# Top-32 attention: two heads per pass on 32-row array tiles, with GpSimd masking each second head

## The edit

A unit is now two heads of one group of 128 queries (16 units, two to a group). TensorE computes both heads of a unit from separate 32-row slices of the operands, without zero padding; the mask term comes from 32-row tiles as well. One PSUM round of 1024 columns holds 512 of each head. VectorE masks the first head of a unit in place, in four pieces of 1024 columns; GpSimd masks the second head with a comparison and a multiplication, adds it to the first, and in each second unit also adds the unit before. The check of exactness is made once for both heads, from four counts. The top-32 steps are interleaved with single candidate searches in place of mask pieces. Three unit slots of scores replace three tile slots, three half-row exponential buffers replace two whole rows, and the sum buffer is gone. The loop over batches is unrolled in the program text.

The diff is cut to the new code of the parts that matter; what it replaces is printed above.

```diff
+        s = st.sb("s", [P, 3, 2, S2])
+        e = st.sb("e", [P, 3, HALF])
         cand, rest = st.sb("cand", [P, 2, CAND]), st.sb("rest", [P, CAND])
+        top, top8 = st.sb("top", [P, 2, 2, K_TOP]), st.sb("top8", [P, 8])
+        ntop, reach = st.sb("ntop", [P, 2, 2]), st.sb("reach", [P, 4])
...
+        def key_round(b, n):
+            return b * (KR + FH * SC) + n
+        def round_of(u, n):
+            return u // FH * (KR + FH * SC) + KR + u % FH * SC + n
+        def e_half(u, x, half):
+            return e[:, (4 * u + 2 * x + half) % 3, :]
+        def slot(u, x):
+            return s[:, u % 3, x, :]
+        def quarter(c):
+            return slice(c * QUART, (c + 1) * QUART)
+        def e_quarter(u, x, c):
+            return e_half(u, x, c // 2)[:, c % 2 * QUART:(c % 2 + 1) * QUART]
         with nc.Block() as block:
...
+                def keep(u, n):
+                    pool.wait_ge(e_ready, 4 * u + 2 + (4 - GQ + n) // 2 + 1)
+                    sb = slot(u, 1)[:, quarter(4 - GQ + n)]
+                    nc.gpsimd.tensor_scalar(sb, sb, top[:, u % 2, 1, K_TOP - 1:K_TOP], None, ALU.is_ge
+                                            ).then_inc(b_kept, 1)
+                def weigh(u, n):
+                    pool.wait_ge(b_kept, GQ * u + n + 1)
+                    sb = slot(u, 1)[:, quarter(4 - GQ + n)]
+                    nc.gpsimd.tensor_tensor(sb, sb, e_quarter(u, 1, 4 - GQ + n), ALU.mult).then_inc(b_masked, 1)
+                def add(u, c):
+                    pool.wait_ge(masked, 4 * u + c + 1)
+                    if c < 2 * DVE_B:
+                        pool.wait_ge(b_split, 2 * DVE_B * u + c + 1)
+                    else:
+                        pool.wait_ge(b_masked, GQ * u + c - 2 * DVE_B + 1)
+                    sa = slot(u, 0)[:, quarter(c)]
+                    nc.gpsimd.tensor_tensor(sa, sa, slot(u, 1)[:, quarter(c)], ALU.add).then_inc(added, 1)
+                for u in range(UNITS):
+                    if u % 2:
+                        for c in range(4):
+                            pool.wait_ge(masked, 4 * u + c + 1)
+                            sa = slot(u, 0)[:, quarter(c)]
+                            nc.gpsimd.tensor_tensor(sa, sa, slot(u - 1, 0)[:, quarter(c)], ALU.add).then_inc(joined, 1)
+                        pool.wait_ge(joined, 4 * (u // 2) + 4)
+                    pool.wait_ge(sound, u + 1)
+                    if GQ:
+                        keep(u, 0)
+                        for n in range(1, GQ):
+                            keep(u, n)
+                            weigh(u, n - 1)
+                            if not DVE_B and n >= 2:
+                                add(u, n - 2)
+                        weigh(u, GQ - 1)
+                    for c in range(0 if DVE_B else 2, 4):
+                        add(u, c)
+                    pool.wait_ge(added, 4 * u + 4)
             @block.tensor
             def _(pe):
...
+                def scores(u, rounds):
+                    b, q, p = u // FH, u // 2 % TPB, u % 2
+                    for n in rounds:
+                        r = round_of(u, n)
+                        if u % FH == 0 and n == 0:
+                            pe.wait_ge(w_free, r)
+                            pe.wait_ge(q_done, b + 1)
+                            pe.wait_ge(picked, b + 1)
+                        else:
+                            pe.wait_ge(w_free, r - 1)
+                        for x in range(2):
+                            h = H4[2 * p + x]
+                            nc.tensor.matmul(work[:, r % 2, x, :], pick[h, n, :], hide[h, :], start=True, stop=False)
+                        for x in range(2):
+                            h = H4[2 * p + x]
+                            ins = nc.tensor.matmul(work[:, r % 2, x, :], qT[h, q * P:(q + 1) * P],
+                                                   kT[h, n * BANK:(n + 1) * BANK], start=False, stop=True)
+                        ins.then_inc(w_ready, 1)
+                def attend(g, steps):
+                    u = 2 * g + 1
                     for t in steps:
+                        use = g * TU + t
                         if t < TU:
+                            pe.wait_ge(added, 4 * u + t // 2 + 1)
+                            if use >= 2:
+                                pe.wait_ge(turn_free, use - 1)
                             for k in range(4):
                                 ins = nc.tensor.transpose(turn[:, t % 2, k * P:(k + 1) * P],
+                                                          slot(u, 0)[:, (4 * t + k) * P:(4 * t + k + 1) * P], m.ident[:])
                             ins.then_inc(turn_ready, 1)
+                        if t == 1:
+                            pe.wait_ge(ctx_landed, g // TPB * 16 + 16)
+                            if g:
+                                pe.wait_ge(cc_ready, g)
                         if t >= 1:
+                            pe.wait_ge(turn_free, use)
                             for k in range(4):
+                                n = 4 * (t - 1) + k
                                 ins = nc.tensor.matmul(acc[:, 0:DV], pT[:, (t - 1) % 2, k * P:(k + 1) * P],
...
+                def candidates(u, x, parts):
+                    for c in parts:
+                        if c % (PARTS // SC) == 0:
+                            dve.wait_ge(w_free, round_of(u, c // (PARTS // SC)) + 1)
                             dve.sem_inc(passed, 1)
+                        ins = v.max(cand[:, x, 8 * c:8 * c + 8], slot(u, x)[:, c * W:(c + 1) * W])
+                        if c == PARTS - 1:
+                            ins.then_inc(cands, 1)
+                def threshold(u, x, k):
+                    tile = 2 * u + x
+                    octet = top[:, u % 2, x, k // 2 * 8:k // 2 * 8 + 8]
+                    if k == 0:
+                        dve.wait_ge(cands, tile + 1)
+                    else:
+                        dve.wait_ge(chain, tile * (2 * ROUNDS - 2) + k)
+                    if k == 2 * ROUNDS - 2 and u >= 2:
+                        if x == 0:
+                            dve.wait_ge(masked, 4 * (u - 1))
+                        else:
+                            if DVE_B < 2:
+                                dve.wait_ge(b_masked, (4 - 2 * DVE_B) * (u - 1))
+                            if DVE_B:
+                                dve.wait_ge(b_split, 2 * DVE_B * (u - 1))
+                    dve.sem_inc(passed, 1)
+                    if k == 1:
+                        v.tensor_scalar(ntop[:, u % 2, x:x + 1], octet[:, 0:1], -1.0, None, ALU.mult)
+                    src = cand[:, x] if k < 2 else rest[:]
+                    if k % 2 == 0:
+                        ins = v.max(octet, src)
...
+                def counts(u, x, k):
+                    least = top[:, u % 2, x, K_TOP - 1:K_TOP]
+                    dve.wait_ge(top_ready, 2 * u + x + 1)
                     if k:
+                        dve.wait_ge(checked, u * (A_LINKS + B_LINKS) + x * A_LINKS + 1)
+                    src = cand[:, x, :] if k == 0 else cand[:, x, :].rearrange("p (c k) -> p c k", k=8)[:, :, 7]
+                    out = rest[:] if k == 0 else rest[:, 0:PARTS]
...
+                def check(u, k):
+                    dve.wait_ge(checked, u * (A_LINKS + B_LINKS) + A_LINKS + k)
+                    if k == 2:
+                        ins = v.tensor_reduce(total[:, 0:1], reach[:], X, ALU.add)
                     elif k == 3:
+                        ins = v.tensor_scalar(fail[:, 0:1], total[:, 0:1], 2 * K_TOP + 0.5, None, ALU.is_ge)
                     elif k == 4:
+                        ins = v.transpose(failT[:], fail[:])
                     elif k == 5:
                         for j in range(4):
+                            ins = v.tensor_reduce(four[0:1, j:j + 1], failT[32 * j:32 * j + 1, :], X, ALU.max)
                     else:
+                        ins = v.tensor_reduce(failed[:, 0:1], four[0:1, :], X, ALU.max)
                     ins.then_inc(checked, 1)
...
+                def mask(u, c):
+                    dve.wait_ge(e_ready, 4 * u + c // 2 + 1)
+                    sa = slot(u, 0)[:, quarter(c)]
+                    v.scalar_tensor_tensor(out=sa, in0=sa, scalar=top[:, u % 2, 0, K_TOP - 1:K_TOP],
+                                           in1=e_quarter(u, 0, c), op0=ALU.is_ge, op1=ALU.mult).then_inc(masked, 1)
...
+                for u in range(UNITS):
+                    b = u // FH
+                    candidates(u, 0, range(early, PARTS))
+                    if u % FH == FH - 1 and b + 1 < B:
+                        dve.wait_ge(w_ready, round_of(u, SC - 1) + 1)
+                        picks(b + 1)
+                    at = 0
+                    for k in range(2 * ROUNDS - 1 + A_LINKS):
+                        if k < 2 * ROUNDS - 1:
+                            threshold(u, 0, k)
+                        else:
+                            counts(u, 0, k - (2 * ROUNDS - 1))
```

(182 more changed lines are left out.)

347 lines of the change are left out of this document (92 added, 255 removed).

## What the kernel has to compute

```python
scores = jnp.einsum('bthd,bghd->bhtg', Q, K) / np.sqrt(DH)       # 4 x 4 x 256 x 4096
scores = jnp.where(vision_mask[:, None, None, :], scores, -jnp.inf)
topv, topi = jax.lax.top_k(scores, K_TOP)                        # K_TOP = 32
probs = jax.nn.softmax(topv, axis=-1)
attn = jnp.zeros_like(scores).at[bi, hi, ti, topi].set(probs)
attn_mean = attn.mean(axis=1)
c_t = jnp.einsum('btg,bgd->btd', attn_mean, V)
```

## The kernel as it stood

| | before |
|---|---|
| median of 3 runs | 3256.73 us (3250.46 to 3256.9) |
| profiled execution | 3243.06 us, span 3241.1 us |
| mean granted TensorE clock | 0.899 |
| TensorE matmul busy | 2644.1 us (82%) |
| VectorE busy | 1641.2 us (51%) |
| ScalarE busy | 1045.5 us (32%) |
| GpSimd busy | 864.1 us (27%) |

### One profiled run, no edit

The page is one execution under the profiler, slowest core; times in us unless marked ns, Lnnn a source line. Parts: engine busy times, 40 slices in busy tenths (PEclk is TensorE's granted clock), DMA queues, the critical chain, the costliest instruction groups (busy, mean ns, idle before and its releaser), DMA issues. The chain is left out here.

```text
span 3241.1 us, 61502 instructions
## 1 busy us (share of the span) xinstructions
PE 2644.1 (82%) x24642; PEld 1700.0 (52%) x24642; DVE 1641.2 (51%) x3696; ACT 1045.5 (32%) x1271; POOL 864.1 (27%) x482
## 2 busy tenths in 40 slices
PE   6889989743266688586999999999999589998588
PEld 3243434331242465244677667667765447777356
DVE  4988888945642244213454454454452444454442
ACT  3555555520311122112433443343343123333111
POOL 0333333420000010001655566566666100000000
PEclk9899989976577889798999999999999689999789
DMA  3001010101001000003001001001000200000342
GB/s 105 1 30 49 30 50 28 40 3 28 0 13 33 21 21 2 28 0 74 1 13 29 2 8 34 2 1 40 2 1 1 80 0 3 3 3 3 158 174 112
DMA packets 63284, 99.53 MB, mean 31 GB/s; under 512 B 8163, under 2 KB 48758, under 8 KB 58664
## 3 DMA queue, kind: packets, MB, share of 16 engines
q1 hardware_dynamic: 62988, 95.77, 9.4%
q0 software_dynamic: 32, 0.03, 0.0%
HBM read 94.71 MB, written 1.05 MB: 30 GB/s over the span
## 5 line engine op out<-in xcount | busy, mean ns | idle before, releaser
L1730 POOL TENSOR_TENSOR ctx_total<-ctx_total,ctx_pT 128x1024 f32<-128x1024 f32 x240 | 564.9, 2354 | 350.1 <-ACT ctx_pT L1927 348.2
L1893 DVE TENSOR_REDUCE ctx_tops<-ctx_sc 128x1 f32<-128x512 f32 x512 | 329.4, 686 | 273.9 <-PE ctx_sc L1818 269.6
L1927 ACT ACTIVATE ctx_pT<-ctx_work 128x1024 f32<-128x1024 f32 x256 | 262.2, 1024 | 541.4 <-PE ctx_work L1777 535.6
L343 POOL TENSOR_TENSOR topk_mix<-topk_mix,topk_e 128x1024 f32<-128x1024 f32 x96 | 223.4, 2357 | 434.4 <-DVE topk_e L546 434.4
L378 PE MATMUL topk_work<-topk_kT,topk_qz 128*128 128x512 f32 x512 | 312.8, 695 | 0.0
L1749 PE MATMUL ctx_acc<-ctx_pT,ctx_v 128*64 128x256 f32 x2048 | 277.5, 392 | 1.2 <-DVE ctx_o_all L1881 1.1
L1777 PE MATMUL ctx_work<-ctx_qT,ctx_kT 64*128 64x256 f32 x2048 | 264.5, 378 | 0.0
L452 DVE MAX8 topk_cand<-topk_s 128x8 f32<-128x128 f32 x1024 | 218.8, 275 | 60.9 <-ACT topk_s L600 59.5
L1777 PEld LDWEIGHTS ctx_work<-ctx_qT,ctx_kT 64*128 64x128 f32 x2048 | 197.0, 189 | 34.1
L1805 PEld LDWEIGHTS ctx_proj<-ctx_wv,ctx_ctxR 64*128 64x128 f32 x3072 | 191.1, 189 | 19.6 <-DVE ctx_v L1905 13.1
L1805 PE MATMUL ctx_proj<-ctx_wv,ctx_ctxR 64*128 64x128 f32 x3072 | 195.5, 274 | 7.0 <-DVE ctx_v L1905 4.8
(11 more groups left out here) (611 smaller groups left out, 4324.9 us busy)
## 6 DMA issues: line engine op xcount, KB each, us to landing
moe_w<-in_moe_w_dram SPq DMA_DIRECT2D x32, 1024.0 KB, 7.8
topk_ctxc<-in_ctxT_dram SPq DMA_DIRECT2D x64, 192.0 KB, 2.8
topk_ctx<-in_ctx_dram SPq DMA_DIRECT2D x4, 3072.0 KB, 12.6
ctx_ctxR<-in_ctxT_dram SPq DMA_DIRECT2D x64, 192.0 KB, 3.6
mlp_w<-in_L_xattn_W_dram SPq DMA_DIRECT2D x2, 1024.0 KB
branches_vw<-in_lat_ws_dram SPq DMA_DIRECT2D x1, 1536.0 KB, 6.7
branches_v<-in_lat_ww_dram SPq DMA_DIRECT2D x1, 1536.0 KB, 14.3
keep_x<-in_x_dram SPq DMA_DIRECT2D x1, 1024.0 KB, 5.3
```

Source lines behind the costliest of these rows:

```text
L343: ins = nc.gpsimd.tensor_tensor(mix[:, i // FH, cols], mix[:, i // FH, cols], e[:, i % 2, cols], ALU.add)
L1730: ins = nc.gpsimd.tensor_tensor(sums, sums, p, ALU.add)
L1893: nc.vector.tensor_reduce(tops[:, k, w // TPB:w // TPB + 1], sc[:, (2 * w + e) % 3, :], X, ALU.max).then_inc(max_free, 1)
L1927: nc.scalar.activation(pT[:, s % PS].rearrange("p e j t -> p e (j t)"), work[:], ACT.Exp).then_inc(p_ready, 1)
```

## Expected

VectorE masks and GpSimd work, excluding each other, were to bound the top-32 stage at 33.5 us a unit against 37.5: 3257 - 64 over 16 units + 8 for boundaries and last unit = 3201 us, range 3155 to 3255.

## Timing with the edit

Run time stayed within half a per cent, up by 0.5%.

| | before | after |
|---|---|---|
| median | 3251.11 us (8 runs, 3247.18 to 3256.9) | 3267.49 us (8 runs, 3260.63 to 3275.3) |
| ratio after/before | | 1.005 (95% interval 1.0034 to 1.0066) |
| profiled execution's span | 3241.1 us | 3272.2 us |
| mean granted TensorE clock | 0.899 | 0.844 |
| TensorE matmul busy | 2644.1 us | 2540.3 us |

The change made the kernel 16 us slower (0.5%). The two profiled executions lie 31 us apart, more than the medians: the one before, at 3243.06 us, was shorter than each of its kernel's eight runs, the one after, at 3274.1 us, among the longer. Of these 31 us the top-32 stage has 23.

The account below looks back on a forecast made before the run.

Parts of the forecast that it names:

- the price of GpSimd's comparison: Top-32 stage, GpSimd: four comparisons a unit, each priced as the copy of 1.04 us, within 27.7 us a unit.
- strongest case for the other side: Row tiles not overlapping or lower TensorE clock, and comparisons dear as additions: 38.5 us a unit, near 3275 us; slower: 0.16.
- The other terms: Top-32 stage: GpSimd 27.7 us a unit, VectorE 28 with waits, masks about 5; estimated 33.5 us a unit against 37.5.
- masks and GpSimd exclude each other: Top-32 stage: two-operand VectorE masks and GpSimd additions exclude each other; masks add about 5 us a unit to GpSimd's time.
- the row tiles work side by side: TensorE, top-32 stage: two 32-row tiles run together, saving about 208 of 416 us of score and mask matmuls.
- a lower clock of the less busy TensorE: Part of the slower case: idle TensorE granted its lower clock for long stretches, 0.78 in a window already half idle.
- the end of the stage: Top-32 stage: batch boundaries and a last unit ending with all of GpSimd's chain return about 8 us.

## Review

### Why the prediction was wrong

The forecast was 3201 us against 3257 us before, a gain of 56 us; the kernel came out at 3267 us, 16 us slower than the kernel before, whose median over eight runs was 3251 us.

**The main cause.** The change fills GpSimd, which then sets the pace of the top-32 stage: it was busy 78.6 of 80 us in the steady part, against 29.2 us before, and for 602 of the 627 us between the start of its first comparison and the end of its last addition. What fills it beyond what was forecast is the comparison of the second head's scores with their threshold, 64 instructions of 128x1024 that take 2.84 us each where nothing hinders them, and 185 us together. With a copy in their place (the comparison left out), and all else the same, the kernel took 3176 us, 91 us less, and a unit (two heads of 128 queries) 32.5 us instead of 37.6. Giving the moved masks back to VectorE alone does not cure it (3293 us), because of the second effect, below: the masks then collide with GpSimd's additions. With the masks back and the additions out of their way it took 3224 us, 44 us less than the changed kernel.

**The step that failed: the price of GpSimd's comparison.** The forecast had no row of this form on GpSimd and took the copy of the same size, 1.04 us. It measured 2.84 us, also more than an addition (2.35 us). 64 x 1.80 us are 115 us of the engine that became the limit. The forecast named the danger as part of its strongest case for the other side: comparisons as dear as additions, together with row tiles that do not overlap or a lower clock, 38.5 us a unit and about 3275 us. That price should have carried the sum: one taken from another kind of instruction is a guess, and on the busiest engine it moves the end almost one for one (with the copy GpSimd's comparison lost 108 us and the kernel 91 us). With a constant in place of the threshold by row the comparison still took 2.77 us, so it is not the reading of the threshold.

The other terms were on balance too dear. The kernel with the copy is the one that the forecast's prices describe, and it took 3176 us where the sum gave 3201. About 6 us of that is the start (3257 us in the sum, 3251 us over more runs); its units took 32.5 us, not the 33.5 us forecast (of which 0.8 us had no term: GpSimd's work of 27.7 us and masks of 5 us make 32.7). The case for the other side does not add up exactly either: 38.5 us a unit gives 3281 us by the sum that gave 3201, not 3275.

**Right: masks and GpSimd exclude each other, but the size was open.** The forecast added about 5 us a unit to GpSimd and little to VectorE. In the changed kernel GpSimd's 224 instructions took 602 us where their uncontended durations give 558 (64 x 2.84 + 160 x 2.35), 44 us or 2.8 us a unit more. VectorE's 64 masks took 185 us where 1.27 us each would give 81: 104 us, 6.5 us a unit. So although VectorE had given half its masks away, its mask time hardly moved, from 190 to 185 us, and its busy time was 69.4 of 80 us, 32.6 us a unit, where the forecast had about 23, or 28 with its waits. The timeline of the changed kernel shows it (start, duration):

```profile
344.56 2.35 POOL L357 TENSOR_TENSOR topk_s<-topk_s,topk_e 128x1024 f32<-128x1024 f32 x1
...
346.27 7.55 DVE L607 SCALAR_TENSOR_TENSOR topk_s<-topk_s,topk_top,topk_e 128x1024 f32<-128x1024 f32 x2 [7.61 <-ACT topk_e L727]
...
346.88 4.66 POOL L366 TENSOR_TENSOR topk_s<-topk_s 128x1024 f32<-128x1024 f32 x2
...
352.76 3.25 POOL L373 TENSOR_TENSOR topk_s<-topk_s 128x1024 f32<-128x1024 f32 x1 [1.23 <-DVE topk_s L607]
```

Two masks of 1.27 us each take 7.55 us. One by one, the first takes 6.35 us: it ends about 1 us after GpSimd has ended its multiplication and both additions, at their usual 2.3 us each, and has run out of ready work. GpSimd then waits 1.23 us for that very mask. The second takes 1.27 us. Two kernels in which VectorE masks all heads show what the collisions cost. With each addition of GpSimd started as soon as its masks were done, the kernel took 3293 us; with the additions held until the unit's last mask, 3224 us. The 70 us between them are the price of running the two at the same moment.

The Trainium skill also has the two engines exclude each other, in its page "SBUF — State Buffer", section "Who interferes with whom": VectorE and GpSimd share a pair of ports, which one instruction holds exclusively for its whole length, and copies, casts and tensor_scalar can contend too where they run in a two-port mode. The trace agrees that they contend: with the masks reduced to a tensor_scalar comparison (the multiplication left out), 0.74 us alone against 1.27 us for the two-operand form, the median was still 2.83 us. In which mode that comparison ran, the trace does not record. The candidate searches, of which there are 1024, were not held up: 0.279 us on average after and 0.275 us before.

**Right: the row tiles work side by side; too high: what they save.** TensorE's timeline before, for two halves of one 1024-column round, at a granted clock of 1.00 (each float32 matmul stands in the trace as two records):

```profile
364.46 0.39 PE L377 MATMUL topk_work<-topk_hide,topk_this 4*128 4x512 bf16 x1
364.78 1.12 PE L378 MATMUL topk_work<-topk_kT,topk_qz 128*128 128x512 f32 x2
365.84 0.39 PE L377 MATMUL topk_work<-topk_hide,topk_this 4*128 4x512 bf16 x1
...
367.21 0.39 PE L377 MATMUL topk_work<-topk_hide,topk_this 4*128 4x512 bf16 x1
```

The same round after, two heads by 512 columns, first at a granted clock of 1.00, then at 0.50:

```profile
351.51 0.39 PE L425 MATMUL topk_work<-topk_hide,topk_pick 32*128 32x512 bf16 x2 [1.20 <-ACT topk_kT L685]
351.74 1.02 PE L428 MATMUL topk_work<-topk_kT,topk_qT 32*128 32x512 f32 x4
352.59 0.38 PE L425 MATMUL topk_work<-topk_hide,topk_pick 32*128 32x512 bf16 x2
```
From 357.97 us:

```profile
357.97 0.63 PE L425 MATMUL topk_work<-topk_hide,topk_pick 32*128 32x512 bf16 x2
358.39 1.91 PE L428 MATMUL topk_work<-topk_kT,topk_qT 32*128 32x512 f32 x4
360.10 0.63 PE L425 MATMUL topk_work<-topk_hide,topk_pick 32*128 32x512 bf16 x2
```

A round took 2.75 us (364.46 to 367.21) and takes 1.08 us at the fast level, 2.4 GHz (351.51 to 352.59), and 2.13 us at the slow one, 1.2 GHz (357.97 to 360.10). The score and mask matmuls fell from 416 to 280 us (208.6 + 71.7), by 136 us where the forecast had 208, as the granted clock was only 0.65 to 0.76 in the windows from 120 us on. TensorE's matmuls fell from 71.9 to 55.2 us of 80. GpSimd set the pace meanwhile; no run shows what this alone is worth.

**A risk that did not decide it: the clock.** The forecast's other side also named a lower clock of the less busy TensorE. It came: 0.76 in the window where it had 1.00, 0.50 in the first 70 us of searches where it had 0.90, 0.844 over the execution against 0.899. The kernel with all masks on VectorE and late additions had 0.843 and was 44 us faster than the changed one and 27 us faster than the kernel before, so the lower clock does not explain the loss. What a higher one would add was not tried.

**Missed with it: the end of the stage.** About 8 us were allowed for batch boundaries and the last unit together. In the two profiled executions, where the stage grew by 23 us, units flowed at 37.6 us against 37.3 us, so nearly all of the loss shows at the end: from the start of the last candidate search to the end of the stage it took 50 us before and 71 us after, because GpSimd, behind already, began its 39 us of work on the last unit only at 673 us, 7 us after VectorE had ended the last mask. With the copy in place of the comparison the same stretch took 52 us, so this loss comes from the dear comparison as well and is no separate cause.

What the joint check, the row tiles and the new buffers are worth one by one was not separated. Together, with all masks on VectorE and late additions, they made the kernel 0.99 times the kernel before.

### What to carry to other kernels

Before moving work to GpSimd, sum its time from rows of the same instruction kind there, and where there is none, take the dearest row at hand as the likely case, though that can still be too low: it was a comparison of 128x1024 at 2.84 us here, against 2.36 us for the dearest row before and 1.27 us for comparison and multiplication together on VectorE. Then ask what runs on VectorE at the same moment: starting a helper's work as early as possible can cost more than letting it wait for a stretch in which VectorE runs instructions that do not collide. An engine that is busy nearly all the time (78.6 of 80 us here) also leaves its backlog as a tail after everything else has ended.

### What the runs showed of the hardware that was not expected

- A GpSimd comparison with a scalar on 128x1024 float32 took 2.84 us (2.77 us with a constant), an addition or multiplication of two tensors 2.35 us and a copy 1.04 us: the instruction with one input is dearer than that with two.
- VectorE's one-operand comparison on the same shape took 0.74 us alone, and collided with GpSimd as the two-operand form of 1.27 us did.
- Where both engines had work queued they took turns in one place: four masks took 13.2 us, 3.3 us each, with each GpSimd addition at 3.0 to 3.3 us instead of 2.35 us. In another a mask of 1.27 us took 6.35 us beside three GpSimd instructions that kept their usual 2.3 us each; the longest took 8.83 us. When it is one and when the other was not tested. The hold-up is inside an instruction's duration in the trace (masks of one form: shortest 1.27 us, median 3.36 us), so that an engine held up in this way looks busy.
